# Local attention and feed-forward written out straight, and the one-token shift taken from TensorE to transfers

## The chip, the cores and the metric

The kernel runs on one core of a Trainium2 chip. The metric is the time of one execution on the device in microseconds (us); the engines are TensorE (PE, with its weight loads PEld), VectorE (DVE), ScalarE (ACT), GpSimd (POOL) and SyncE (SP), whose only work here is to issue transfers.

## The reference, cut to what matters

Four blocks follow each other, each as `x = x + layernorm(block(layernorm(x)))`: a long convolution, a two-layer local attention with feed-forward, a causal attention and a mixture of experts. The change touches the second block alone. There `x` holds 16 batches of 512 tokens of 128 values; one tile is 128 tokens, one batch four tiles. DIM is 128, HEADS 8, and the hidden width of the feed-forward 341.

```python
def shift_token(t):
    t1, t2 = jnp.split(t, 2, axis=-1)
    t2 = jnp.pad(t2, ((0, 0), (1, 0), (0, 0)))[:, :-1]
    return jnp.concatenate([t1, t2], axis=-1)

def _layer(x, wqkv, qs, ksc, wo, lg, lb, w1, b1, w2, b2):
    h = shift_token(x)
    ...
    o = local_attention(q, k, v)
    x = x + o @ wo
    h = shift_token(x)
    mu = h.mean(-1, keepdims=True)
    var = h.var(-1, keepdims=True)
    h = (h - mu) / jnp.sqrt(var + 1e-05) * lg + lb
    h = h @ w1 + b1
    a, g = jnp.split(h, 2, axis=-1)
    h = a * jax.nn.gelu(g, approximate=False)
    x = x + h @ w2 + b2
    return x
for l in range(DEPTH):      # DEPTH = 2
    x = _layer(...)
```

So the second half of every token's 128 values is replaced by that of the token before it, at the head of each attention and of each feed-forward.

## The kernel before

The stream `S` lies in SBUF as 128 partitions (tokens of a tile) by 64 tiles by 128 values. The layers are a hardware loop, `nc.Fori(0, DEPTH)`, over two stages: `local_attention`, then `feed_forward`, each a block in which every engine has its own program and a barrier at the end. Waits between engines are on counting semaphores.

Attention runs over the 64 tiles as a software pipeline: in one slot each engine works on a tile, the tile before it and up to four further back. `run()` writes the first four slots and the last three out and puts the middle into a hardware loop of four tiles a pass, `eng.Fori(1, NB)` with 15 passes. The values that its waits compare with grow with the tile, so the engine's program computes them into registers: the rows REGISTER_ALU and ISA below, and FUSED_REGOPS in the trace. `settle()` is an own semaphore step that gathers waits ahead of an instruction.

Feed-forward runs over the 16 batches in slots: slot n takes batch n through the layer norm, batch n-1 through `w1` and the gelu, and batch n-2 through `w2`. Its loop has two batches a pass, `eng.Fori(1, NB // 2)` with 7 passes. In one slot, by engine:

- PE: four transposes (L858) of the normed batch n-1; the two shift products (L864, L866), which multiply batch n by a 128x128 shift matrix and a carry matrix into the PSUM tile `shifted`; 24 products of batch n-2 with `w2` (L874), which wait for the third `z`; then gate and value products of batch n-1 (L886, L893) in three chunks of 128, 128 and 85 columns.
- DVE: the statistics of batch n (L123 to L135), from `S` and `shifted`; the update of `S` for batch n-2 (L942, waits for `w2` and `xb`); `-mean*rstd` (L151, waits for POOL's power); `z` of chunk 0 (L950); the norm of the unshifted half (L145); `z` of chunks 1 and 2 (L950).
- POOL: the power that gives 1/sqrt(var) (L139, which waits for the update of batch n-2 and for the normed batch n-1), then `xb`, the stream plus the bias (L842).
- ACT: the transposed batch to SBUF (L914), gelu of chunks 0 and 1 (L922), the norm of the shifted half from PSUM (L158), gelu of chunk 2.
- SP: at the start of the stage the attention weights of the next layer.

`hb` is counted up by both engines that write the normed batch, `upd` by the update, `z` by each product with the gelu.

## Time and profile before

| | |
|---|---|
| median of 3 runs | 2815.87 us (2812.4 to 2817.53) |
| the profiled execution | 2813.6 us |
| span of that execution | 2811.8 us |
| mean granted TensorE clock | 0.955 |
| PE busy | 2507.7 us, 89% |
| DVE busy | 2118.3 us, 75% |
| ACT busy | 1788.9 us, 64% |
| POOL busy | 1352.6 us, 48% |

The span runs from the first to the last instruction, so 1.8 us of the profiled execution lie outside of it. By its instructions' starts it divides into the convolution (to 96.6 us), attention of layer 0 (to 711.9), feed-forward of layer 0 (to 873.8), attention of layer 1 (to 1490.8), feed-forward of layer 1 (to 1651.8) and the rest, which the change leaves as it is. Busy shares of the whole span say little about a stage; the sections below read single stretches.

### The profile page before, as it was taken

To read this page: it belongs to the slowest core of one execution; us is meant where nothing else is said; L and a number is where in the kernel's file an instruction comes from. 1 tells how busy PE (TensorE), PEld (TensorE's weight loads), DVE (VectorE), ACT (ScalarE), POOL (GpSimd) and SP (SyncE) were. 2 spreads that over 40 slices of the span, in tenths; PEclk is the share of its full clock that TensorE was granted. 3 is DMA by queue.
4 is the path that set the end of the run, shared out by engine and by line. 5 is a ranking of instruction groups with operands and counts; after the bars stand their busy time and mean duration, and the time that the engine had idled before them with its cause. 6 is when DMAs were issued, how large, how long until landed. Compare 5 with 4: busy or idle time off the path is not lost. (4 is left out here: it accounts for less than half of the span.)

```text
span 2811.8 us, 67770 instructions
## 1 busy us (share of the span) xinstructions
PE 2507.7 (89%) x21568; PEld 1553.1 (55%) x21568; DVE 2118.3 (75%) x5845; ACT 1788.9 (64%) x4219; POOL 1352.6 (48%) x1491
## 2 busy tenths in 40 slices
PE   5699999999898999999998966699999999699997
PEld 2366666666564666666665633345555555355443
DVE  7677777787575878777775666688888888288997
ACT  7777777777344777777774445446666666556665
POOL 6666565655223565666651244323333333345565
PEclk8799999999999999999999986789999999899999
DMA  4111111111001111111110003412222221000000
GB/s 118 29 27 30 27 30 27 30 27 27 17 0 25 27 30 30 27 30 27 30 27 18 0 11 96 122 54 67 65 64 62 68 67 53 2 8 12 12 16 16
DMA packets 66226, 102.40 MB, mean 36 GB/s; under 512 B 16404, under 2 KB 42576, under 8 KB 61392
## 3 DMA queue, kind: packets, MB, share of 16 engines
q1 hardware_dynamic: 65088, 100.73, 13.8%
q8 instruction: 42, 0.69, 0.1%
q10 hardware_dynamic: 1040, 0.52, 0.1%
q14 instruction: 56, 0.46, 0.1%
HBM read 49.58 MB, written 16.78 MB: 24 GB/s over the span
## 5 line engine op out<-in xcount | busy, mean ns | idle before, releaser
L547 POOL TENSOR_TENSOR rot_a<-rot_a,rot_b 128x512 f32<-128x512 f32 x256 | 326.5, 1275 | 453.5 <-DVE rot_b L735 453.5
L1450 DVE TENSOR_REDUCE maxima<-scores_a 128x1 f32<-128x512 f32 (+3 forms) x1024 | 429.9, 482 | 75.2 <-PE scores_a L1350 70.7
L1430 ACT ACTIVATE probs_t<-scores_b 128x1024 f32<-128x1024 f32 x256 | 261.6, 1022 | 228.7 <-PE scores_b L1397 228.7
L1332 POOL TENSOR_SCALAR_AFFINE_SELECT probs_t<-probs_t 128x384 f32<-128x384 f32 (+1 forms) x512 | 196.8, 409 | 398.6 <-ACT probs_t L1432 398.6
L551 POOL TENSOR_TENSOR rnorm<-sumsq,mhalf 128x16 f32<-128x16 f32 x128 | 372.8, 2913 | 14.9
L709 ACT ACTIVATE probs<-scores_ps,score_neg_max 128x128 f32<-128x128 f32 x1024 | 278.8, 384 | 79.6 <-DVE score_neg_max L754 79.6
L570 PE MATMUL qk_ps<-wq,ht 128*128 128x512 f32 x512 | 259.9, 631 | 10.8 <-issue 5.8
L754 DVE TENSOR_REDUCE score_neg_max<-scores_ps 128x8 f32<-128x1024 f32 x128 | 156.8, 1225 | 134.6 <-PE scores_ps L627 134.6
L1348 PE MATMUL scores_a<-k_stack,q_stack 96*128 96x512 bf16 (+3 forms) x1024 | 243.4, 309 | 10.1 <-PEq L1034 6.6
L584 PE MATMUL ring<-ident,qk_normed 128*128 128x128 f32 x1024 | 158.2, 278 | 48.1 <-ACT v L671 43.4
L1397 PE MATMUL scores_b<-q_stack,k_stack 128*128 128x512 bf16 (+3 forms) x1024 | 184.0, 302 | 16.2 <-ACT probs_t L1430 12.5
L1350 PE MATMUL scores_a<-mk 128*128 128x128 bf16 x1024 | 198.0, 224 | 0.0
L584 PEld LDWEIGHTS ring<-ident,qk_normed 128*128 128x128 f32 x1024 | 118.3, 141 | 142.6 <-issue 115.7
L734 DVE TENSOR_TENSOR rot_a<-qk_ps,rot_scaled 128x512 f32<-128x512 f32 x256 | 175.9, 687 | 27.1 <-ACT squares L667 8.0
L1363 PE MATMUL o_t_quad<-probs_t,values_quad 128*32 128x512 f32 (+3 forms) x2048 | 177.2, 441 | 4.0 <-POOL probs_t L1332 4.0
L667 ACT ACTIVATE squares<-qk_ps 128x512 f32<-128x512 f32 x256 | 157.6, 618 | 28.3 <-PE qk_ps L570 20.5
L735 DVE TENSOR_TENSOR rot_b<-qk_ps,rot_scaled 128x512 f32<-128x512 f32 x256 | 174.1, 680 | 0.0
L1821 DVE SCALAR_TENSOR_TENSOR acc<-experts,gates,acc 128x128 f32<-128x128 f32 x576 | 160.2, 342 | 13.8 <-PE experts L1646 13.6
L776 DVE TENSOR_TENSOR qk_normed<-rot_a,rnorm 128x1024 f32<-128x1024 f32 x128 | 155.6, 1216 | 9.3 <-POOL rot_a L547 9.3
L742 DVE TENSOR_REDUCE sumsq<-squares 128x8 f32<-128x512 f32 x256 | 162.4, 676 | 0.0
L694 ACT ACTIVATE probs_t<-ring 128x512 f32<-128x512 f32 x256 | 139.1, 594 | 35.5 <-PE ring L612 35.5
L1397 PEld LDWEIGHTS scores_b<-q_stack,k_stack 128*128 128x128 bf16 x1024 | 84.7, 98 | 136.0 <-ACT probs_t L1432 38.1
(199 smaller groups left out, 6126.0 us busy)
## 6 DMA issues: line engine op xcount, KB each, us to landing
vx<-v SPq DMA_DIRECT2D x256, 130.0 KB, 2.3
q_stack<-qk_split SPq DMA_DIRECT2D x96, 192.0 KB
k_stack<-qk_split SPq DMA_DIRECT2D x96, 192.0 KB
qk_split<-qk_parts SPq DMA_DIRECT2D x16, 768.0 KB, 3.7
out_dram<-out SPq DMA_DIRECT2D x16, 256.0 KB, 2.3
wq<-in_L_ffn_wqkv SPq DMA_DIRECT2D x3, 768.0 KB, 4.6
q_stack<-neg_max_parts SPq DMA_DIRECT2D x96, 8.0 KB, 2.3
w_routed<-in_L_ffn_Wr SPq DMA_DIRECT2D x1, 1024.0 KB, 5.3
```

The source lines that it names most:

```text
L547: pool.tensor_tensor(A1[:, io], A1[:, io], A2[:, io], ALU.add).then_inc(q["radd"].sem, 1)
L551: pool.tensor_tensor(rn[:, :], ss[:, :], mhalf[:, :], ALU.pow).then_inc(q["rn"].sem, 1)
L570: last = pe.matmul(QK[:, k * INNER:(k + 1) * INNER], HT[:, (t - 1) % TB * P:((t - 1) % TB + 1) * P], wq[:, k * INNER:(k + 1) * INNER], sta ...
L584: last = pe.transpose(R[1 - k][:, p * P:(p + 1) * P], QKN[:, k * INNER + p * P:k * INNER + (p + 1) * P], ident[:, :])
L709: last = act.activation(PP[:, j, :], SCH[:, j, :], ACT.Exp, bias=mx[:, j:j + 1])
L1332: pool.affine_select(diag, diag, [[0, n_], [1, P]], ALU.is_ge, 0.0, base=0, channel_multiplier=-1).then_inc(cut.sem, 1)
L1348: pe.matmul(o, q[0:MAXR, hh, i * P:(i + 1) * P], k[0:MAXR, hh, 0:(i + 1) * P], start=True, stop=False, skip_group_check=True)
L1350: last = pe.matmul(o[:, i * P:], mk[:, 5, :], mk[:, 3, :], start=False, stop=True, skip_group_check=True)
L1363: last = pe.matmul(OP[CW * c:CW * (c + 1), j * P:], VS[u][:, j, c, :], PT[u][c][:, OFT[j]:OFT[j] + (TB - j) * P], start=(j == 0), stop=(j ...
L1397: last = pe.matmul(o, k[0:FULL, hh, j * P:(j + 1) * P], q[0:FULL, hh, j * P:], start=True, stop=True)
L1430: act.activation(PT[u][c][:, 0:1024], B[:, 0:1024], ACT.Exp).then_inc(ex.sem, 1)
L1450: last = dve.tensor_reduce(MX[g][:, hh % GH, i:i + 1], A[:, OFF[i]:OFF[i] + (i + 1) * P], AX, ALU.max)
```

## The change

The three loops (layers, attention's tiles, feed-forward's batches) become Python loops that write every slot out, so that each wait compares with a constant; the calls of `settle()` in these stages and in the norm go. The two shift products per batch become two SBUF-to-SBUF transfers on SP's queue into `SHB[u]`, two buffers in turn: one of 127 partitions with four runs of 64 values each, and a small one of three runs that carries the last token of a tile to the next. Batches 0 and 1 are issued at the end of attention, after the stream's update (`xadd`); batch b at once when batch b-2 is normed (`hb`). Statistics and ACT's norm read `SHB[u]` in SBUF in place of `shifted` in PSUM. The load of the next layer's attention weights moves from the start of feed-forward to behind the shift transfers, and is not issued in the last layer. The two loads of the shift matrices, 64 KB each, go from the convolution stage; a small memset per buffer comes.

```diff
+            def shift_batch(sp, b, u):
+
+                half = D // 2
+                sp.dma_start(SHB[u][1:P, :, :], S[0:P - 1, bass.ds(b * TB, TB), half:D])\
+                  .then_inc(sems_f["shd"][u].sem, 16)
+                sp.dma_start(SHB[u][0:1, 1:TB, :], S[P - 1:P, bass.ds(b * TB, TB - 1), half:D])\
+                  .then_inc(sems_f["shd"][u].sem, 16)
...
-            with nc.Fori(0, DEPTH) as L:
-                local_attention(nc, L, sb, ps, steps, sems_a, env)
-                feed_forward(nc, L, sb, ps, steps, sems_f, env)
+            for L in range(DEPTH):
...
+                local_attention(nc, L, sbl, psl, steps, sems_a, env)
+                feed_forward(nc, L, sbl, psl, steps, sems_f, env)
...
-            for t in range(TB):
-                one(0, t, t)
-            with eng.Fori(1, NB) as b:
-                for t in range(TB):
-                    one(b, t)
-            for t in range(LAST):
-                one(NB, t, NT + t)
+            for n in range(NT + LAST):
+                one(n // TB, n % TB, n)
...
                 run(sp, slot)
+                for b in range(2):
+                    sp.wait_ge(q["xadd"].sem, q["xadd"].at(num(b, TB - 1)))
+                    env["shift_batch"](sp, b, b)
...
-            for n in range(2):
-                one(0, n, n)
-            with eng.Fori(1, NB // 2) as g:
-                for u in range(2):
-                    one(g, u)
-            for n in range(2):
-                one(NB // 2, n, NB + n)
+            for n in range(NB + 2):
+                slot(n, n % 2, lambda k: 0 <= n - k < NB)
...
-                env["load_attention"](sp, env["DEPTH"] - 1 - L)
-                sp.wait_ge(env["sems_a"]["w_in"].sem, (L + 2) * (16 * 8))
-                settle(sp, ready)
+                def slot(b, u, has):
+                    if has(0) and has(2):
+                        sp.wait_ge(q["hb"].sem, q["hb"].at(base + b - 2))
+                        env["shift_batch"](sp, b, u)
+                run(sp, slot)
+                if L + 1 < env["DEPTH"]:
+                    env["load_attention"](sp, L + 1)
+                    sp.wait_ge(env["sems_a"]["w_in"].sem, (L + 2) * (16 * 8))
...
-                    if has(0):
-
-                        if has(1):
-                            pe.wait_ge(q["hb"].sem, q["hb"].at(n - 1))
-                        pe.matmul(SH[:, :, :], shiftm[:, 0, :], S[:, bass.ds(b * TB, TB), HALF:D],
-                                  start=True, stop=False, skip_group_check=True)
-                        pe.matmul(SH[:, 1:TB, :], shiftm[:, 1, :], S[:, bass.ds(b * TB, TB - 1), HALF:D],
-                                  start=False, stop=True, skip_group_check=True).then_inc(q["sh"].sem, 1)
...
-                        ln.apply_act(act, n, lambda t: [HB[:, t, HALF:D]], lambda t: [SH[:, t, :]])\
+                        ln.apply_act(act, n, lambda t: [HB[:, t, HALF:D]], lambda t: [SHB[u][:, t, :]])\
...
-                    pieces = lambda t: [S[:, b * TB + t, 0:HALF], SH[:, t, :]]
+                    pieces = lambda t: [S[:, b * TB + t, 0:HALF], SHB[u][:, t, :]]
                     if has(0):
-                        dve.wait_ge(q["sh"].sem, q["sh"].at(n))
+                        dve.wait_ge(q["shd"][u].sem, (n - u) * 16 + 32)
                         ln.stats(dve, n, pieces)
```

On POOL, one slot of the feed-forward loop of before (names: `ffn_ln_rs` is the power's result, `x_b` the stream plus bias) reads:

```order
L840 ISA [waits ffn_upd]
L138 ISA [waits ffn_hb]
L139 TENSOR_TENSOR ffn_ln_rs<-ffn_ln_ve,mhalf 128x4 [waits ffn_ln_var]
L842 ISA
L842 TENSOR_TENSOR x_b_0<-S,b 128x512
```

and the same place of the change, from the slot of batch 0 to that of batch 2, the first of the former loop:

```order
L839 TENSOR_TENSOR x_b_0_0<-S,b 128x512
L137 TENSOR_TENSOR ffn_ln_rs<-ffn_ln_ve,mhalf 128x4 [waits ffn_ln_var,ffn_hb]
L839 TENSOR_TENSOR x_b_1_0<-S,b 128x512
L137 TENSOR_TENSOR ffn_ln_rs<-ffn_ln_ve,mhalf 128x4 [waits ffn_ln_var,ffn_hb,ffn_upd]
L839 TENSOR_TENSOR x_b_0_0<-S,b 128x512
```

The register operations that carried the waits for `upd` and `hb` are gone; the power itself carries the last named wait, `upd`, and the others stand ahead of it.

On PE, the feed-forward slot of before from the transposes to the first product with `w2`:

```order
L854 ISA
L858 MATMUL h_t_ps<-ident,h_normed 128x128 [waits ffn_ht,ffn_hb]
L858 MATMUL h_t_ps<-ident,h_normed 128x128 x3
L864 ISA [waits ffn_hb]
L864 MATMUL shifted<-S,shift 128x256
L866 MATMUL shifted<-S,shift 128x192
L869 ISA
L874 MATMUL ffn_out<-w,z_0 128x128 [waits ffn_upd,ffn_z]
```

and of the change, where the transposes are followed by the products at once:

```order
L880 MATMUL a_ps_0<-h_t,w 85x512 [waits ffn_z]
L855 MATMUL h_t_ps<-ident,h_normed 128x128 [waits ffn_ht,ffn_hb]
L855 MATMUL h_t_ps<-ident,h_normed 128x128 x3
L863 MATMUL ffn_out<-w,z_0_0 128x128 [waits ffn_upd,ffn_z]
L863 MATMUL ffn_out<-w,z_1_0 128x128
```

The products with `w2` wait for the same two semaphores as before; what stood between is gone.

On PE, the end of a pass of the attention loop of before, from the last product with the values to the first with `wq` of the next pass:

```order
L654 MATMUL o_ps<-vx,probs_t 64x65
L494 REGISTER_ALU
L494 COMPARE_AND_BRANCH
L562 REGISTER_ALU
L564 REGISTER_ALU [waits att_ht]
L567 ISA [waits att_xadd]
L570 MATMUL qk_ps<-wq,ht 128x512 [waits att_rot,att_sq]
```

and the same place of the change:

```order
L654 MATMUL o_ps<-v,probs_t 64x65
L655 MATMUL o_ps<-vx_0,probs_t 64x65
L573 MATMUL qk_ps<-wq,ht 128x512 [waits att_rot,att_sq,att_xadd,att_ht]
L573 MATMUL qk_ps<-wq,ht 128x512 [waits att_sq,att_rot]
L578 MATMUL ring_0<-wq,ht 128x512 [waits att_ept]
```

The branch and three register operations between the two products are gone.

On SP, the end of attention and the start of feed-forward in the change (`vx` is a copy of the values that attention needs):

```order
L534 DMA vx_0<-v 64x520
L213 DMA s_shifted<-S 127x4x64 [waits att_xadd]
L215 DMA s_shifted<-S 1x3x64
L213 DMA s_shifted<-S 127x4x64 [waits att_xadd]
L215 DMA s_shifted<-S 1x3x64
L521 UNCONDITIONAL_BRANCH
L814 UNCONDITIONAL_BRANCH [waits barrier_Pool_Activation_PE_DVE_SP_release]
L213 DMA s_shifted<-S 127x4x64 [waits ffn_hb]
```

Four transfers are issued ahead of the barrier, and two more per batch behind it, each pair behind a wait for `hb`.

## Rows read from the trace of the kernel before

**Rows 1.** Waits of PE, 200 to 600 us: us in total, times, longest.
```profile
PE ring L584 <- ACT v L671: 14.7, 43, 0.3
PE qk_ps L570 <- issue: 2.2, 11, 0.2
```

**Rows 2.** Line L754 in four stretches: ns min/median/max, first and last start.
```profile
L754 DVE TENSOR_REDUCE score_neg_max<-scores_ps x57: 1224/1225/1225, 132.3 to 653.7; 128x8 f32<-128x1024 f32 x57
...
L754 DVE TENSOR_REDUCE score_neg_max<-scores_ps x4: 1224/1225/1225, 393.0 to 420.8; 128x8 f32<-128x1024 f32 x4
...
L754 DVE TENSOR_REDUCE score_neg_max<-scores_ps x1: 1225/1225/1225, 115.4 to 115.4; 128x8 f32<-128x1024 f32 x1
...
L754 DVE TENSOR_REDUCE score_neg_max<-scores_ps x1: 1225/1225/1225, 895.0 to 895.0; 128x8 f32<-128x1024 f32 x1
```

**Rows 3.** Timeline at two stage ends: start us, us, work [idle before <-releaser].
```profile
95.95 0.48 ACT L321 ACTIVATE S<-X,stat_shift,stat_rstd 128x128 f32<-128x128 f32 x1
...
871.27 1.61 PE L874 MATMUL ffn_out<-w,z 85*128 85x128 f32 x13
...
872.92 0.69 DVE L942 TENSOR_TENSOR S<-ffn_out,x_b 128x512 f32<-128x512 f32 x1 [3.04 <-PE ffn_out L874]
```

**Rows 4.** Line L942, 740 to 856 us: first and last start.
```profile
L942 DVE TENSOR_TENSOR S<-ffn_out,x_b x13: 691/692/693, 742.3 to 854.8; 128x512 f32 x13
```

**Rows 5.** Timeline of one feed-forward slot, 779 to 786.2 us.
```profile
778.84 0.72 PE L874 MATMUL ffn_out<-w,z 128*128 128x128 f32 x5
...
779.82 0.69 DVE L942 TENSOR_TENSOR S<-ffn_out,x_b 128x512 f32 x1 [0.89 <-PE ffn_out L874]
...
780.77 1.02 POOL L139 TENSOR_TENSOR ffn_ln_rs<-ffn_ln_ve,mhalf 128x4 f32<-128x4 f32 x1 [7.11 <-DVE S L942]
...
781.83 1.23 DVE L151 SCALAR_TENSOR_TENSOR ffn_ln_sh<-ffn_ln_mv,ffn_ln_rs 128x4 f32<-128x4 f32 x1 [1.32 <-POOL ffn_ln_rs L139]
...
783.10 1.29 ACT L158 ACTIVATE h_normed<-shifted,ffn_ln_sh,ffn_ln_rs 128x64 f32<-128x64 f32 x4 [0.16 <-DVE ffn_ln_sh L151]
...
784.27 0.68 ACT L922 ACTIVATE gelu<-g_ps,b 85x512 f32<-85x512 f32 x1
784.53 1.40 DVE L950 SCALAR_TENSOR_TENSOR z<-a_ps,b,gelu 128x512 f32<-128x512 f32 x2
...
784.77 0.60 PE L858 MATMUL h_t_ps<-ident,h_normed 128*128 128x128 f32 x4
...
785.20 0.60 PE L864 MATMUL shifted<-S,shift 128*128 x2
...
785.99 0.49 PE L874 MATMUL ffn_out<-w,z 128*128 128x128 f32 x2
```

**Rows 6.** Timeline of the last slot's PE, which has no shift products.
```profile
861.00 0.38 PE L874 MATMUL ffn_out<-w,z 128*128 128x128 f32 x1 [0.62 <-DVE z L950]
```

**Rows 7.** Timeline of attention, 402 to 409 us, DVE and POOL.
```profile
407.30 0.68 DVE L735 TENSOR_TENSOR rot_b<-qk_ps,rot_scaled 128x512 f32<-128x512 f32 x1
...
408.06 1.28 POOL L547 TENSOR_TENSOR rot_a<-rot_a,rot_b 128x512 f32<-128x512 f32 x1 [3.39 <-DVE rot_b L735]
```

**Rows 8.** Timeline of the start of feed-forward, layer 0.
```profile
714.14 0.23 DVE L123 BATCH_NORM_STATS2 ffn_ln_st<-S 128x6 f32<-128x64 f32 x1 [2.46 <-PE shifted L866]
```

**Rows 9.** Groups of ACT by form, 0 to 97 us: busy us, mean ns.
```profile
L321 ACT ACTIVATE conv_in<-X,stat_shift,stat_rstd 128x128 f32<-128x128 f32 x64 | 27.0, 534 | 12.8 <-POOL stat_shift L362 10.0 <-PE conv_out L437 2.7
L321 ACT ACTIVATE conv_normed<-conv_out,stat_shift,stat_rstd 128x128 f32<-128x128 f32 x64 | 24.6, 501 | 7.3 <-POOL stat_shift L362 7.3
```

**Rows 10.** Transfers in 101.85:102.2, 2504.3:2504.9, 1860.05:1860.28: packets, MB, share of 16 engines.
```profile
q1 hardware_dynamic: 67, 0.03, 32.2%
...
q1 hardware_dynamic: 335, 0.17, 90.7%
...
q1 hardware_dynamic: 48, 0.01, 18.6%
...
q_stack<-neg_max_parts SPq DMA_DIRECT2D x2, 8.0 KB, 1.9
```

**Rows 11.** SP's last issues in attention, layer 0.
```profile
687.20 1.10 SPq L532 DMA_DIRECT2D vx<-v  x2
```

More of the change, by code:

```diff
@@ L119, in pieces_stats @@
             def pieces_stats(self, dve, pieces):
-                settle(dve, ready)
                 for t in range(TB):
@@ L127, in aggregate @@
                 dve.wait_ge(self.done.sem, self.done.at(n, 1))
-                settle(dve, ready)
                 for t in range(TB):
@@ L180, in program @@
             rot_in = steps("rot_in")
-            shiftm = sb("shift", [P, 2, P], ctx=layers)
-            shift_in = steps("shift_in")
+            SHB = [sb(f"s_shifted{u}", [P, TB, D // 2], ctx=layers) for u in range(2)]
             VN = [sb(f"v{t}", [P, HEADS, DH + 1], ctx=layers) for t in range(TB)]
@@ L227, in program, with sbl, psl @@
             env = dict(locals())
-            with nc.Fori(0, DEPTH) as L:
-                local_attention(nc, L, sb, ps, steps, sems_a, env)
-                feed_forward(nc, L, sb, ps, steps, sems_f, env)
+            for L in range(DEPTH):
+                def sbl(name, *shape, **where):
+                    return sb(f"{name}_{L}", *shape, **where)
+                def psl(name, *shape):
+                    return ps(f"{name}_{L}", *shape)
+                local_attention(nc, L, sbl, psl, steps, sems_a, env)
+                feed_forward(nc, L, sbl, psl, steps, sems_f, env)
         env = dict(locals())
@@ L238, in conv_stage @@
         env[k] for k in ("NB", "X", "S", "x", "filt", "ident", "mk", "mhalf", "ready"))
-    masks, rot, rotc, shiftm, VN, KEYS, HT = (
-        env[k] for k in ("masks", "rot", "rotc", "shiftm", "VN", "KT", "HT"))
+    masks, rot, rotc, SHB, VN, KEYS, HT = (
+        env[k] for k in ("masks", "rot", "rotc", "SHB", "VN", "KT", "HT"))
     D2, bat, wat = (env[k] for k in ("D2", "bat", "wat"))
@@ L260, in conv_stage @@
         consts, hank_in = steps("constants"), steps("hankel_in")
-        rot_in, shift_in = env["rot_in"], env["shift_in"]
+        rot_in = env["rot_in"]
         x_in = [steps(f"x_in{j}") for j in range(len(LOADS))]
@@ L294, in _ @@
                 sp.dma_start(rotc[:, :, :, :], rot).then_inc(rot_in.sem, 16)
-                for k in range(2):
-                    sp.dma_start(shiftm[:, k, :], masks[2 + k]).then_inc(shift_in.sem, 16)
                 env["load_attention"](sp, 0)
@@ L308, in _ @@
                 sp.wait_ge(rot_in.sem, 16)
-                sp.wait_ge(shift_in.sem, 32)
             @block.scalar
@@ L379, in _ @@
                 dve.memset(HT[:, 0:1], 0.0)
+                for a in SHB:
+                    dve.memset(a[0:1, 0, :], 0.0)
                 for s in SLOTS:
@@ L487, in run, with one @@
         def run(eng, slot):
-            def one(b, t, n=None):
-                has = lambda k: n is None or 0 <= n - k < NT
+            def one(b, t, n):
+                has = lambda k: 0 <= n - k < NT
                 slot(b, t, lambda k: num(*back(b, t, k, TB)) if k <= TB else num(*back(b - 1, t, k - TB, TB)), has)
-            for t in range(TB):
-                one(0, t, t)
-            with eng.Fori(1, NB) as b:
-                for t in range(TB):
-                    one(b, t)
-            for t in range(LAST):
-                one(NB, t, NT + t)
+            for n in range(NT + LAST):
+                one(n // TB, n % TB, n)
         USES = [("v", 1, 0, "ev", 1), ("q", 2, 1, "eq", 1), ("k", 2, 0, "ek", 1), ("p0", 3, 1, "ept", 1),
@@ L526, in slot @@
                         sp.wait_ge(q["ev"].sem, q["ev"].at(item(1)))
-                        settle(sp, ready)
                         if has(5):
                             sp.wait_ge(q["pv"].sem, q["pv"].at(item(5)))
-                        settle(sp, ready)
                         for lo, src in ((0, VN[t1]), (WIN, VN[(t1 - 1) % TB])):
@@ L540, in slot @@
                             pool.wait_ge(q["hps"].sem, q["hps"].at(item(2)))
-                        settle(pool, ready)
                         pool.tensor_copy(xst[t % 2][:, :], S[:, b * TB + t, :]).then_inc(q["xst"].sem, 1)
@@ L568, in slot @@
                                 pe.wait_ge(q["sq"].sem, q["sq"].at(item(2), k + 1))
-                                settle(pe, ready)
                             last = pe.matmul(QK[:, k * INNER:(k + 1) * INNER], HT[:, (t - 1) % TB * P:((t - 1) % TB + 1) * P],
@@ L598, in slot @@
                             pe.wait_ge(q["ex"].sem, q["ex"].at(item(3)))
-                            settle(pe, ready)
                         for half, own_mask in ((0, 1 if t2 == 0 else 0), (1, 2)):
@@ L616, in slot @@
                         pe.wait_ge(q["ek"].sem, q["ek"].at(item(2)))
-                        settle(pe, ready)
                         for p in range(NG):
@@ L706, in slot @@
                                 act.wait_ge(q["pt"].sem, q["pt"].at(item(3), k + 1))
-                            settle(act, ready)
                             for j in range(4 * k, 4 * k + 4):
@@ L783, in ffn_sems @@
 def ffn_sems(steps, Norm, ctx):
-    per = dict(w_in=1, sh=1, hb=2, tp=1, ht=1, g=3, a=3, ge=3, z=3, w2=1, xb=1, upd=1)
+    per = dict(w_in=1, hb=2, tp=1, ht=1, g=3, a=3, ge=3, z=3, w2=1, xb=1, upd=1)
     made = {k: steps("ffn_" + k, v) for k, v in per.items()}
     made["ln"] = Norm("ffn_ln", ctx, 2, on_act=True)
+    made["shd"] = [steps(f"ffn_shifted{u}") for u in range(2)]
     return made
 def feed_forward(nc, L, sb, ps, steps, q, env):
-    NB, S, ident, shiftm, CH, HID, ready = (env[k] for k in ("NB", "S", "ident", "shiftm", "CH", "HID", "ready"))
+    NB, S, ident, SHB, CH, HID, ready = (env[k] for k in ("NB", "S", "ident", "SHB", "CH", "HID", "ready"))
     ln = q["ln"]
@@ L801, in feed_forward @@
         XB = [sb(f"x_b2_{u}", [P, TB, D], ctx=ctx) for u in range(2)]
-        SH = ps("shifted", [P, TB, HALF], ctx)
         TP = ps("h_t_ps", [P, SEQ], ctx)
@@ L809, in run @@
         def run(eng, slot):
-            def one(g, u, n=None):
-                has = lambda k: n is None or 0 <= n - k < NB
-                slot(g * 2 + u, u, has)
-            for n in range(2):
-                one(0, n, n)
-            with eng.Fori(1, NB // 2) as g:
-                for u in range(2):
-                    one(g, u)
-            for n in range(2):
-                one(NB // 2, n, NB + n)
+            for n in range(NB + 2):
+                slot(n, n % 2, lambda k: 0 <= n - k < NB)
         with nc.Block() as block:
@@ L841, in slot @@
                         ln.power(pool, n)
-                        pool.tensor_tensor(XB[u][:, :, :], S[:, bass.ds(b * TB, TB), :],
+                        pool.tensor_tensor(XB[u][:, :, :], S[:, b * TB:(b + 1) * TB, :],
                                            b2t[:, :].unsqueeze(1).to_broadcast([P, TB, D]), ALU.add)\
@@ L884, in slot @@
                                 pe.wait_ge(q["ge"].sem, q["ge"].at(n - 2, 2 if c == 1 else 3))
-                            settle(pe, ready)
                             pe.matmul(GP[c % 2][0:m, :], w1t[:, HID + c * P:HID + c * P + m], HF[:, :],
@@ L891, in slot @@
                                 pe.wait_ge(q["z"].sem, q["z"].at(n - 2, 2 if c == 1 else 3))
-                            settle(pe, ready)
                             pe.matmul(AP_[c % 2][0:m, :], w1t[:, c * P:c * P + m], HF[:, :],
@@ L941, in slot @@
                         dve.wait_ge(q["xb"].sem, q["xb"].at(n - 2))
-                        dve.tensor_tensor(S[:, bass.ds((b - 2) * TB, TB), :], OB[:, :, :], XB[u][:, :, :], ALU.add)\
+                        dve.tensor_tensor(S[:, (b - 2) * TB:(b - 1) * TB, :], OB[:, :, :], XB[u][:, :, :], ALU.add)\
                             .then_inc(q["upd"].sem, 1)
```

1 line of the change is left out of this document (removed).

## The prediction

> **What bounds the kernel now.** The change touches attention and feed-forward alone, so I leave the page's busy shares aside and ask of each of the two stages which wait ends last in its steady state.
>
> In attention I read the waits of PE over 400 us [rows 1]: 14.7 us for one transpose that waits for ACT, 0.34 us in each of 43 tiles, and 2.2 us "issue" ahead of L570, 0.20 us eleven times. PE is otherwise back to back, so PE sets the pace. Eleven times in 43 tiles is once per pass of four tiles. The starts of L754, which DVE runs once a tile, say the same from the other side [rows 2]: four tiles inside a pass start 27.8 us apart in all, 9.25 us a tile, while 57 tiles over 14 turns of the loop take 521.4 us, which is 3.4 us more than 56 x 9.25. The turn of the loop costs about 0.24 us.
>
> In feed-forward, 12 slots take 112.5 us [rows 4], 9.375 us each. PE looks full there, but its busy time is no proof: matmul ends are modelled. So I follow one slot from the end of the products with `w2` [rows 5]: 778.84 + 0.72 = 779.56; DVE's update starts at 779.82 (hop 0.26) and ends at 780.51; POOL's power starts at 780.77 (hop 0.26) and ends at 781.79; L151 runs from 781.83 to 783.06; then z(0), the norm and z(1), z(2) follow on DVE without a gap up to 785.93; the next products with `w2` start at 785.99. The loop closes over DVE and POOL, not over PE. The proof is the last slot, which has no shift products: there PE waits 0.62 us for `z` [rows 6]. With the shift products, the same 0.62 us lie between the end of the transposes (784.77 + 0.60 = 785.37) and 785.99. The shift products fill a wait.
>
> **The change part by part.**
>
> *Turns of the attention loop.* Gone: 14 x 0.24 = 3.4 us a layer, **6.8 us**. The chain inside a tile keeps its instructions and waits; 9.25 us stays.
>
> *Turn of the layer loop.* The last work before attention of layer 0 ends at 95.95 + 0.48 = 96.43, that before layer 1 at 872.92 + 0.69 = 873.61 [rows 3]; the first L754 follow at 115.4 and 895.0 [rows 2], after 19.0 and 21.4 us. The difference, **2.4 us**, is what the turn costs there; 2 to 3 as bounds, since the two starts differ in what they load.
>
> *The shift products in the steady state.* 785.20 to 785.99, 0.78 us a slot [rows 5], cost nothing now, because z(2) covers them. Taking them away gains nothing by itself; without that cover it would be 0.78 us x 28 slots, 22 us.
>
> *The hops of the chain.* Both 0.26 us hops pass register operations that hold the wait. In the change the update holds the wait for `w2` itself, and the power that for `upd`. The same two hops, held by the instruction itself, stand in the trace: the last update starts at 872.92, after products that end at 871.27 + 1.61 = 872.88 [rows 3], 0.04 us; POOL's L547 starts at 408.06, after DVE's 407.30 + 0.68 = 407.98 [rows 7], 0.08 us. So each hop can lose 0.15 to 0.22 us, 0.33 to 0.40 together.
>
> Against it: what is late next is gelu of chunk 2 on ACT, which ends at 784.95, while z(2), half of the 1.40 us that begin at 784.53, wants it at about 785.2. That is 0.25 us to spare. ACT's norm ahead of it now reads SBUF: L321 from SBUF takes 534 ns, from PSUM 501 [rows 9], 33 ns x 4 = 0.13 us. The wait of this norm for L151 moves from the instruction to a step ahead of it, which I put at 0.1 us, half of the hop's loss. Spare 0.25 less 0.23 leaves the chain its gain of 0.33 less the part that ACT does not follow (0.05 to 0.1). I take 0.26 us a slot, between 0 and 0.40: 14 slots x 2 layers x 0.26 = **7.3 us**.
>
> *Start of feed-forward.* DVE's first statistics start 2.46 us after its last work, because they wait for the shift products [rows 8]. With the transfer landed they can start with the stage, about 2 us earlier; in the second slot the products no longer stand ahead of the first gate product, at the slow start some 0.4 us more. Per layer 1.5 to 3; **4.5 us** for both. The cover is this: SP's last issue in attention ends at 687.20 + 1.10 = 688.3 [rows 11], and the statistics of batch 0 would start about 24 us later, those of batch 1 later still.
>
> *The transfers.* SP does nothing else in feed-forward. The load of the next weights queues behind the last pair, which waits for `hb` of batch 13, some three slots before the stage ends. So only the landing matters. Batch b may be issued when b-2 is normed, just before the transposes of its slot (784.77). DVE comes to the statistics of b one slot after z(2), 785.93 + 9.375 = 795.31, and stands idle 0.89 us ahead of the update [rows 5]: 10.5 + 0.9 us, less two periods' shortening of 0.26, is a cover of about 10.9 us.
>
> The price: a transfer does not always spread over 16 engines. In the first stretch of [rows 10] the 85-row chunk of `w2` arrives, 512 bytes a row, and keeps 32.2% of the engines busy, 5 of 16; the 128-row store of the second stretch keeps 90.7%. 85 is 5 x 17; 127 has no divisor up to 16, so I count the shift transfer, 127 x 4 = 508 runs of 256 bytes, on one engine. A run of 256 bytes from SBUF to SBUF: 18.6% of 16 engines over 0.23 us are 685 ns for 48 packets, 32 of 256 bytes and 16 that signal: 14 ns each if both kinds cost alike, 21 ns if a signal costs nothing. I take 17. So 508 x 17 = 8.6 us; with the 1.9 us that the small transfer took to land, 10.5 us, or 2.4 us if it did spread. Both are below 10.9, the first by little.
>
> By the Trainium skill, DMA: Bandwidth & Descriptors, "Why a DMA increments its semaphore by 16 and not by 1", a transfer uses the largest number of engines up to 16 that divides the slowest dimension on both sides, and 127 partitions give 1. By that rule the trace's five engines for 85 rows agree, and the shift takes the 10.5 us.
>
> *Small things.* The loads of the shift matrices and the memsets stand in the convolution, off its path; that the last layer no longer reloads weights frees nothing that waits.
>
> Sum: 6.8 + 2.4 + 7.3 + 4.5 = 21.0 us off the profiled execution's 2813.6, 2792.6. The median of the runs shown is 2.3 us above that execution; I give 2793.
>
> **The rivals.**
>
> *The shift lands late, and the kernel is slower.* Place: the statistics of batch b, two slots after `hb` of b-2. The loop over two slots lasts the landing plus the rest, so each us beyond 10.9 lengthens every slot by half: 14 us in 28 slots. The gain of 21.0 is lost at 1.5 us too late, a landing of 12.4 us or (12.4 - 1.9) / 508 = 21 ns a run, the upper bound above. At the price of 512-byte runs, 32.2% x 16 x 350 ns / 67 = 27 ns [rows 10], it lands after 15.6 us: +66, about 2858. For it: one engine has never carried 508 runs here, and the margin is 0.4 us. Against it: these ns are an engine's whole time for a packet, and packets that queue up may overlap. That it is late at all 0.14, enough to be slower 0.09.
>
> *PE was the bound after all.* Then the removed 0.78 us count in full, 28 x 0.78 = 22 in place of 7.3: 2778. PE's wait in the slot without these products speaks against it [rows 6]. 0.08.
>
> *The chain gains nothing:* ACT's norm with its slower source and later wait makes z(2) late by what the hops gave. 2813.6 - 13.7 = 2800. The spare of 0.25 us against 0.23 makes it possible. 0.16.
>
> *Straight code does not arrive in time.* All engines now run code that is fetched once and never again. For it nothing but the amount; against it the first tiles of attention, written out before too. If it stalls a tile by 0.2 us, the loop's gain is gone and the time is about 2806 to 2815. 0.06.
>
> **Numbers.** Forecast 0.56, late shift 0.14, chain without gain 0.16, PE bound 0.08, code 0.06. A difference of 0.2%, 5.6 us, is about what a measurement of this kernel can tell from none. Faster: 0.56 + 0.08 + 0.16 + 0.05 of the late shift + 0.01 = 0.86; same 0.04; slower 0.10. The forecast's own range is 2784 to 2800 (chain 0 to 0.40 us a slot, start 3 to 6, layer 2 to 3.8). For 8 in 10 it reaches down to the PE bound and up over the code's stall: 2777 to 2812.
>
> **What would show it.** Right: L754 every 9.25 us without a longer step; the update's period 9.0 to 9.2; the update 0.05 to 0.1 us behind the products' end, the power likewise behind the update; first statistics about 0.4 us after the stage's start; no DVE wait for the shift's transfer in the steady state; landing near 10 us. Wrong: a DVE wait for the transfer ahead of the statistics in every slot, a period above 9.4, or PE without any wait for `z`.

## The result, and the profile after

The changed kernel takes 2788.37 us in the median (2787.75 to 2789.71, 4 runs), the kernel before 2814.47 us in the runs beside it (2812.4 to 2817.53): ratio 0.9907, interval 0.989 to 0.9924, so 0.9% less and clear of the noise. The profiled execution took 2787.75 us with a span of 2786.0 us, against 2813.6 and 2811.8.

The two views that bound the stages before, taken again after the change. First the starts of L754 over the same 57 tiles, and PE's waits from 200 to 600 us, which answer to [rows 1, 2]:

```profile
L754 DVE TENSOR_REDUCE score_neg_max<-scores_ps x57: 1224/1225/1225, 129.9 to 647.8; 128x8 f32<-128x1024 f32 x57
...
PE ring L587 <- ACT v L672: 15.0, 44, 0.3
```

The 57 tiles take 517.9 us in place of 521.4, which is 9.25 us for each of the 56 steps. No step of these is longer, and the wait of PE for "issue" is gone from the list. What bounds a tile, PE with its one wait for ACT, is as before.

The updates of the feed-forward (L942 is now L929), and one slot from the end of the products with `w2`, which answer to [rows 4, 5]:

```profile
L929 DVE TENSOR_TENSOR S<-ffn_out,x_b x13: 692/692/693, 742.5 to 851.1; 128x512 f32<-128x512 f32 x13
...
768.73 0.83 PE L863 MATMUL ffn_out<-w,z 128*128 128x128 f32 x6
769.60 0.69 DVE L929 TENSOR_TENSOR S<-ffn_out,x_b 128x512 f32<-128x512 f32 x1 [1.35 <-PE ffn_out L863]
770.38 1.02 POOL L137 TENSOR_TENSOR ffn_ln_rs<-ffn_ln_ve,mhalf 128x4 f32<-128x4 f32 x1 [6.78 <-DVE S L929]
771.37 1.29 POOL L839 TENSOR_TENSOR x_b<-S,b 128x512 f32<-128x512 f32 x1
771.43 1.25 DVE L149 SCALAR_TENSOR_TENSOR ffn_ln_sh<-ffn_ln_mv,ffn_ln_rs 128x4 f32<-128x4 f32 x1 [1.13 <-POOL ffn_ln_rs L137]
772.77 1.43 ACT L156 ACTIVATE h_normed<-s_shifted,ffn_ln_sh,ffn_ln_rs 128x64 f32<-128x64 f32 x4
774.11 0.67 ACT L909 ACTIVATE gelu<-g_ps,b 85x512 f32<-85x512 f32 x1
774.15 1.47 DVE L937 SCALAR_TENSOR_TENSOR z<-a_ps,b,gelu 128x512 f32<-128x512 f32 x2
774.56 0.60 PE L855 MATMUL h_t_ps<-ident,h_normed 128*128 128x128 f32 x4
775.55 0.21 DVE L122 BATCH_NORM_STATS2 ffn_ln_st<-S 128x6 f32<-128x64 f32 x1
775.68 0.49 PE L863 MATMUL ffn_out<-w,z 128*128 128x128 f32 x2 [0.52 <-DVE z L937]
```

Twelve slots take 108.6 us, 9.05 each, in place of 112.5. The products end at 768.73 + 0.83 = 769.56 and the update starts 0.04 us later; it ends at 770.29 and the power starts 0.09 us later. Both hops were 0.26 us. PE now waits for `z` where the shift products stood, and the statistics follow z(2) without a wait for the transfer. Behind them DVE stands idle for 1.35 us ahead of the update, 0.89 before.

SP's issues of one batch (SPq: time that the issue holds SP's queue), and what the transfer's packets took of 16 engines (packets, MB, share) from 776 to 779 us:

```profile
774.26 0.71 SPq L213 DMA_DIRECT2D s_shifted<-S  x1
775.01 6.45 SPq L215 DMA_DIRECT2D s_shifted<-S  x1
...
q1 hardware_dynamic: 199, 0.05, 7.6%
```

One engine of 16 is 6.25%, so the 7.6% fits one engine whose packets overlap a little. The 508 runs follow each other on it every 14.1 ns, from 775.62 to 783.05 with what signals: 8.8 us after the issue. The statistics of that batch start at 784.60, 1.55 us later.

The first statistics of the feed-forward, in layer 0 and layer 1, which answer to [rows 8]:

```profile
705.54 0.23 DVE L122 BATCH_NORM_STATS2 ffn_ln_st<-S 128x6 f32<-128x64 f32 x1 [0.39 <-PEq L521]
...
1470.11 0.23 DVE L122 BATCH_NORM_STATS2 ffn_ln_st<-S 128x6 f32<-128x64 f32 x1 [0.39 <-PEq L521]
```

Where the 25.7 us of the span went, between markers that both traces have (L321 of [rows 3] is the last norm):

| stretch | before | after | difference |
|---|---|---|---|
| convolution, to its last norm | 96.4 | 95.7 | -0.7 |
| to the first L754, layer 0 | 19.0 | 17.5 | -1.5 |
| to the first statistics of feed-forward 0 | 598.8 | 592.4 | -6.4 |
| to the last update of feed-forward 0 | 158.8 | 154.5 | -4.3 |
| to the first L754, layer 1 | 22.1 | 16.9 | -5.1 |
| to the first statistics of feed-forward 1 | 597.2 | 593.2 | -4.1 |
| to the last update of feed-forward 1 | 158.7 | 154.5 | -4.2 |
| the rest | 1160.9 | 1161.5 | +0.6 |

### The profile page after: what moved, and what is told of

Read it like the earlier page. It is cut to its first block and busy times, and to the rows that moved or that the text cites. A ratio compares the mean times of both kernels' runs of the same rounds, so it can differ in the third digit from the quotient of the medians.

```text
span 2786.0 us, 63322 instructions
## 1 busy us (share of the span) xinstructions
PE 2463.8 (88%) x21354; PEld 1532.4 (55%) x21440; DVE 2105.9 (76%) x5847; ACT 1783.9 (64%) x4218; POOL 1353.5 (49%) x1491
## 5 line engine op out<-in xcount | busy, mean ns | idle before, releaser
L754 DVE TENSOR_REDUCE score_neg_max<-scores_ps 128x8 f32<-128x1024 f32 x128 | 156.8, 1225 | 140.8 <-PE scores_ps L628 140.8
L1384 PE MATMUL scores_b<-q_stack,k_stack 128*128 128x256 bf16 (+3 forms) x938 | 164.0, 294 | 29.0 <-ACT probs_t L1419 10.2
L1725 ACT ACTIVATE products<-experts_act,gates 128x128 f32<-128x128 f32 x384 | 109.2, 373 | 77.7 <-PE experts_act L1643 77.7
```

## The experiments

The theory from here on: the gain comes from waits on constants (turns and hops), and the transfers are worth next to nothing, because the products that they replace stood under z(2). The rival: TensorE's 0.78 us a slot were on the path, and the transfers give them back.

**e1, the products back.** The kernel after with the shift products of before on PE and no shift transfers.

```diff
-                        sp.wait_ge(q["hb"].sem, q["hb"].at(base + b - 2))
-                        env["shift_batch"](sp, b, u)
...
+                        pe.matmul(SH[:, :, :], shiftm[:, 0, :], S[:, b * TB:(b + 1) * TB, HALF:D], ...
+                        pe.matmul(SH[:, 1:TB, :], shiftm[:, 1, :], S[:, b * TB:(b + 1) * TB - 1, HALF:D], ...
```

> The change with the two shift products back on PE and no shift transfers; all waits stay constants, all code straight. Theory (the shorter hops on DVE and POOL give the gain of feed-forward; the products alone cost little): the update's period lands between the change's 9.05 and 9.25 us, since 0.78 us of products meet 0.5 us that PE now waits for z; the start of feed-forward loses about 2 us in each layer; total about 2795 to 2800. Rival (taking the products off PE gave the gain): period back at 9.37, total 2801 or more.

Measured: 2789.96 us (2785.7 to 2791.46), ratio 0.992 [0.9904, 0.9937]. This can't be told from the change itself. The updates, and PE's only wait for `z` from 745 to 850 us:

```profile
L923 DVE TENSOR_TENSOR S<-ffn_out,x_b x13: 691/692/693, 742.8 to 851.0; 128x512 f32<-128x512 f32 x13
...
PE ffn_out L857 <- DVE z L931: 0.4, 1, 0.4
```

108.2 / 12 = 9.02 us a slot, even 0.03 less than with the transfers. My expectation of some cost was wrong: in the slot there is none. But the second row shows how near it is. That one wait is of the last slots, which have no products; in all others PE goes from one product to the next without a gap. An empty list of waits alone proves little, since PE's was empty over this stretch before the change too; but e10 below shortens the chains beside PE and comes to the same 9.02 us. So PE's own work with the shift products is 9.02 us a slot. It had 0.35 us to spare in the slot of 9.375, and the shorter hops use up just that.

**e2, the transfers alone.** The kernel before with its loops and `settle()`, and the transfers in place of the products (the reverse of e1's edit, made in the kernel before).

> The kernel before with the shift by transfers in place of products, all hardware loops and register waits kept. Theory: period stays at 9.37 us (to 9.5, since ACT now reads SBUF), the start of feed-forward gains up to 2 us a layer; total 2810 to 2816 against 2814.5. Rival: period 9.05, total about 2801.

Measured: 2811.42 us (2808.11 to 2813.26), ratio 0.9996 [0.9986, 1.0005]: no difference. Twelve updates start from 740.7 to 843.6 us, 9.355 apart; PE waits for `z`, which it did not before:

```profile
L951 DVE TENSOR_TENSOR S<-ffn_out,x_b x12: 692/692/693, 740.7 to 843.6; 128x512 f32 x12
...
PE ffn_out L883 <- DVE z L959: 7.0, 11, 0.6
```

The start of feed-forward does gain, as expected: DVE stands idle for 0.64 us ahead of the first statistics, in place of 2.46 in layer 0 and 1.63 in layer 1. In the whole time this can't be told from the noise.

e1 and e2 together settle it: the written-out code without the transfers takes 22.6 us off the 2812.58 us that the kernel before took beside these runs, the transfers without the written-out code 1.2 us, which the interval can't tell from nothing.

**e3, attention's tile loop back; e4, the layers alone written out.** e3 is the kernel after with the loop of 15 passes, and its `settle()`, in attention; e4 is the kernel before with the layer loop alone as a Python loop.

```diff
 e3
-            for n in range(NT + LAST):
-                one(n // TB, n % TB, n)
+            with eng.Fori(1, NB) as b:
+                for t in range(TB):
+                    one(b, t)
 e4
-            with nc.Fori(0, DEPTH) as L:
+            for L in range(DEPTH):
```

> The change with attention's loop of four tiles a pass and its register waits back; layers and feed-forward stay straight. Theory (a turn of the loop costs 0.24 us of PE): one long step of 9.49 us in four tiles again, 14 turns a layer, +6.8 to 7.2 us, total about 2795.5. Rival (the gain in attention came from elsewhere): steps of 9.25 us throughout, total 2788 to 2790.

> The kernel before with only the loop over the layers written out; tile and batch loops, register waits of these loops and shift products stay. Theory: the turn of the layer loop is worth 2.4 to 3 us, and the table load of ACT at the head of the first attention goes or moves, which is worth up to 2 us more; total 2810 to 2812. Rival: the turn costs nothing that is not hidden, 2814.5.

Measured: e3 2794.09 us (2791.24 to 2796.53), ratio 0.9934 [0.9918, 0.9951]; e4 2807.29 us (2804.19 to 2809.3), ratio 0.9978 [0.9968, 0.9987]. The starts of L754 in e3 and then e4, over the same 57 tiles:

```profile
L766 DVE TENSOR_REDUCE score_neg_max<-scores_ps x57: 1224/1225/1225, 130.9 to 650.4; 128x8 f32<-128x1024 f32 x57
```

```profile
L759 DVE TENSOR_REDUCE score_neg_max<-scores_ps x57: 1224/1225/1225, 132.5 to 652.0; 128x8 f32<-128x1024 f32 x57
```

Both take 519.5 us. So a turn costs (519.5 - 517.9) / 14 = 0.12 us once the layer is a constant, where I had expected 0.24, and 0.25 us where the layer is a register as well (521.4). About half of the turn's price, and of the attention term, goes with the layer loop. The other 0.12 us hold the branch, the tile loop's registers and `settle()`, which no run takes apart. e4 is 2.7 us faster than its theory's 2810, because I had not counted that the turns of both layers get cheaper too, by 1.8 and 1.6 us.

**e7, the hops back.** The kernel after with `settle()` again ahead of POOL's power and DVE's update.

```diff
+                        settle(pool, ready)
+                        settle(dve, ready)
```

> The change with one semaphore step of the engine itself put between the waits and the instruction at two places of feed-forward: ahead of POOL's power and ahead of DVE's update; nothing else. Theory (the two hops are the gain of 0.33 us a slot): the update starts again about 0.2 us or more after the products' end, the power likewise after the update, and the period goes from 9.05 back to 9.25 to 9.4; total 2794 to 2798. Rival (the gain came from the register operations elsewhere): 9.05, 2788.

Measured in a single run: 2796.57 us. The updates, and the two hops in one slot:

```profile
L931 DVE TENSOR_TENSOR S<-ffn_out,x_b x13: 691/692/692, 741.8 to 853.6; 128x512 f32<-128x512 f32 x13
...
777.74 1.17 PE L864 MATMUL ffn_out<-w,z 128*128 128x128 f32 x9
...
779.09 0.69 DVE L931 TENSOR_TENSOR S<-ffn_out,x_b 128x512 f32<-128x512 f32 x1 [1.50 <-PE ffn_out L864]
779.98 1.02 POOL L137 TENSOR_TENSOR ffn_ln_rs<-ffn_ln_ve,mhalf 128x4 f32<-128x4 f32 x1 [7.04 <-DVE S L931]
```

9.32 us a slot; the hops are 779.09 - 778.91 = 0.18 and 779.98 - 779.78 = 0.20. So two waits in steps of their own cost 0.27 us a slot though they compare with constants, and only 0.055 of the 0.325 us are left for the registers and the rest of the rewriting. This is the term, shown by itself.

**e5, every transfer twice; e6, the transfer spread.** e5 issues each 127-row transfer a second time, into a buffer that nothing reads; e6 cuts it into 112 rows and 15 rows.

```diff
 e6
-                sp.dma_start(SHB[u][1:P, :, :], S[0:P - 1, ...
+                for lo, hi in ((0, 112), (112, P - 1)):
+                    sp.dma_start(SHB[u][lo + 1:hi + 1, :, :], S[lo:hi, ...
```

> The change with a second 127-partition transfer of the same size into a spare buffer ahead of every shift transfer (the spare is read by nobody). Theory (one transfer is 508 runs in a row on one transfer engine, 14.1 ns each, landing 8.8 us after its issue, hidden by about 1.5 us): two of them keep that engine busy for 14.3 us a batch, more than a slot, so the update's period goes to 14.3 to 15 us and the total to about 2940. If only the landing counted and not the engine's throughput: a landing near 16 us, period about 11.4, total about 2854. Rival (the transfers spread or are far from the edge): 9.05 us, 2788.

> The kernel after the change, the 127-row transfer split into one of 112 rows (a count that 16 divides) and one of 15 rows. Theory (the 508 runs stand on one DMA engine because 127 has no divisor up to 16, and the landing is hidden): the rows' runs spread over 16 and 15 engines and land 2 to 3 us after the issue in place of 8.8, the time stays within 0.2% of the change (2783 to 2794 us), and SP's last small issue no longer takes 6.4 us. Rival 1 (the landing still costs something, for instance at the first slots): 2782 us or less. Rival 2 (three issues a batch or 508 short runs on all engines disturb other transfers): 2794 us or more.

Measured: e5 2962.66 us in a single run; e6 2790.38 us (2789.25 to 2794.33), ratio 0.9915 [0.99, 0.993]. First the updates of e5, what DVE waits for from 745 to 850 us, and the first statistics; then e6: SP's issues of one batch, and the packets from 775.6 to 777 us.

```profile
L940 DVE TENSOR_TENSOR S<-ffn_out,x_b x9: 691/691/693, 751.7 to 867.8; 128x512 f32<-128x512 f32 x9
...
DVE ffn_ln_st L122 <- DMA s_shifted<-S: 45.2, 7, 6.8
...
713.25 0.23 DVE L122 BATCH_NORM_STATS2 ffn_ln_st<-S 128x6 f32<-128x64 f32 x1 [6.98 <-PEq L529]
```

```profile
774.52 1.58 SPq L214 DMA_DIRECT2D s_shifted<-S  x2
776.14 0.74 SPq L216 DMA_DIRECT2D s_shifted<-S  x1
...
q1 hardware_dynamic: 539, 0.13, 45.0%
```

In e5 the slot is 14.5 us long: 2 x 508 runs x 14.1 ns are 14.3 us, so the one engine sets the pace, and the rival of the late shift is real. The whole time is 22 us above the theory's 2940. Part of that stands at the start of the stage, where the others wait until SP is done with its issues: 6.98 us ahead of the first statistics, 0.39 in the change. In the change two margins cover the landing, the 1.55 us above and the 1.35 us that DVE then stands idle ahead of the update. So by these rows a later landing begins to cost at about 2.9 us; that is an estimate, and no run tried it.

In e6 the packets end at 777.57, 3.05 us after the issue, and the time does not move: a landing that is hidden is worth nothing when it is made shorter.

**e8 to e10, what bounds the slot now.** e8 moves POOL's wait for `upd` from the power to `x_b` behind it. e9 has, beside that, ACT's norm of the shifted half ahead of gelu 1 in place of gelu 2. e10 is e9 with the products of e1.

```diff
 e8
                         if has(0):
-                        if has(2):
-                            pool.wait_ge(q["upd"].sem, q["upd"].at(n - 2))
                             ... power ...
+                        if has(2):
+                            pool.wait_ge(q["upd"].sem, q["upd"].at(n - 2))
 e9
-                            if c == 1 and has(0):
+                            if c == 0 and has(0):
```

> The change with POOL's power put ahead of its wait for the update, which then stands between the power and the sum with the bias. The chain loses the power and its hop, 1.1 us, and perhaps L149's wait beside POOL, 1 us. Theory (what is late next is ACT: gelu 1, norm of the shifted half, gelu 2 stand in this order and gelu 1 waits for PE): the period falls by 0.1 us or less, to 8.95 to 9.05, total 2785 to 2789. Rival (DVE and POOL alone set the slot): period 8.4, PE's own work, total 2770.

> As the run with the early power, and ACT's norm of the shifted half ahead of gelu 1 in place of behind it. Theory: now nothing but PE is left, 4 transposes, 24 products with w2 and 12 gate and value products, 8.4 us; period 8.4 to 8.6, total 2770 to 2776. Rival (DVE's own work or the landing of the shift transfer is next): period 8.8 or more, 2781 or more.

> The kernel of e9 (period 8.94 us) with the two shift products back on PE behind the transposes and without the transfers. In e9, PE's transposes end about 0.4 us ahead of z(2), so 0.78 us of products no longer fit under it. Theory (the products are free only as far as z(2) covers them, and in the faster loop they cover 0.4 of 0.78 us): period 9.2 to 9.35 us, time 2793 to 2800 us. Rival (the products are free in this schedule too, as in e1): period 8.9 to 9.0 us, time 2785 to 2790 us.

Measured: e8 2788.41 us (2786.88 to 2791.44), ratio 0.9914 [0.9897, 0.993], 9.04 us a slot; e9 2786.98 us (2784.08 to 2789.45), ratio 0.9902 [0.9885, 0.9918], 8.94 us; e10 2792.5 us (2791.17 to 2793.01), ratio 0.9923 [0.9909, 0.9936], 9.02 us. The updates of e8, e9 and e10:

```profile
L929 DVE TENSOR_TENSOR S<-ffn_out,x_b x13: 691/691/692, 741.7 to 850.2; 128x512 f32<-128x512 f32 x13
...
L929 DVE TENSOR_TENSOR S<-ffn_out,x_b x13: 692/692/693, 740.8 to 848.1; 128x512 f32<-128x512 f32 x13
...
L923 DVE TENSOR_TENSOR S<-ffn_out,x_b x13: 691/692/692, 742.2 to 850.4; 128x512 f32<-128x512 f32 x13
```

A slot of e8, then of e9, then the products of e10 up to those with `w2`:

```profile
767.61 1.02 POOL L137 TENSOR_TENSOR ffn_ln_rs<-ffn_ln_ve,mhalf 128x4 f32<-128x4 f32 x1 [5.79 <-DVE ffn_ln_ve L133]
...
769.43 0.15 DVE L149 SCALAR_TENSOR_TENSOR ffn_ln_sh<-ffn_ln_mv,ffn_ln_rs 128x4 f32<-128x4 f32 x1
...
774.09 0.75 DVE L937 SCALAR_TENSOR_TENSOR z<-a_ps,b,gelu 85x512 f32<-85x512 f32 x1 [1.07 <-ACT gelu L909]
```

```profile
771.71 1.02 PE L880 MATMUL a_ps<-h_t,w 128*85 128x512 f32 x2
772.57 0.60 PE L855 MATMUL h_t_ps<-ident,h_normed 128*128 128x128 f32 x4
773.57 2.94 PE L863 MATMUL ffn_out<-w,z 128*128 128x128 f32 x24 [0.40 <-DVE z L937]
...
772.77 0.75 DVE L937 SCALAR_TENSOR_TENSOR z<-a_ps,b,gelu 85x512 f32<-85x512 f32 x1 [0.86 <-PE a_ps L880]
```

```profile
774.24 0.60 PE L841 MATMUL h_t_ps<-ident,h_normed 128*128 128x128 f32 x4
...
775.43 2.84 PE L857 MATMUL ffn_out<-w,z 128*128 128x128 f32 x24
```

e8 takes the power and L149 off the loop, 2.1 us of DVE's waiting and work, and gains nothing: the last gelu on ACT is as late as before, and z(2) waits for it. e9 takes that away as well and gains 0.1 us a slot, where I had expected 0.5: what is left is PE's own order, the third value product (772.73 by its modelled end), z(2) at 772.77, `w2` at 773.57. In e10 the products stand in that gap again and the slot is 9.02 us, PE's full work as in e1. I had expected 9.2 or more: I had taken the 0.40 us of wait for all of PE's spare time, but it is counted from the modelled end of the transposes, and the 24 products behind a wait take 2.94 us, those without one 2.84. From the transposes' start to that of the products with `w2` it is 1.00 us in e9 and 1.19 in e10. So the transfers are worth 0.08 to 0.09 us a slot in this order, 2 to 3 us in 28 slots, and nothing in the order of the change. (The whole times of e9 and e10 are 5.5 us apart; the intervals of their ratios overlap.) e9 is the fastest of the kernels here by its median, but its interval covers the change's.

## Why the prediction was right

**The sum: right in its mechanism, and near by some luck.** 21.0 us were forecast, 26.1 came in the medians and 25.7 in the span. The terms that the stages show are the turns (7.0), the feed-forward behind its first statistics (8.5) and its start (3.3): 18.8 us, where 6.8, 7.3 and 4.5 make 18.6. That they agree so well is luck, for the start came out smaller by about what the chain came out larger. The other 6.9 us, of which 2.4 were forecast, lie in the heads and ends of the stages, which are read below and stay in part unexplained. The stated range, 2784 to 2800, is 2 us lower than its own bounds give (2813.6 less 27.8, and less 11.8: 2786 to 2802); the measured median lies in both.

**What bounds the slot: right, and narrower than it said.** "The loop closes over DVE and POOL, not over PE" holds: e2 takes 0.78 us of PE's work away and gains 0.02 us a slot. The margin is not the one that [rows 5, 6] suggest, where the products just fill 0.62 us of wait. PE's full slot is 9.02 us (e1), so 0.35 us of the 9.375 were to spare, in places that no row of PE's waits names, as the 1.04 us from a gate product's start at 782.83 to the value product's at 783.87, where 0.86 is usual; and the products were free only down to a slot of 9.02.

**Hops: the right mechanism, sized a little low.** 0.26 us a slot was taken of a possible 0.40, 0.325 came: 9.1 us for 28 slots, or 8.5 by the whole stages, in place of 7.3. What I feared from ACT came as computed: its norm reads SBUF and takes 1.43 us in place of 1.29. But gelu 2 ends at 774.78 and z(2) is free to begin at 774.88, so 0.10 us of ACT's spare time are left, and the chain keeps its gain. The rival "the chain gains nothing" had the right engine, for e8 shows ACT as what is next, but ACT would have had to be another 0.10 us later to cost anything, and more than 0.4 us later to take the whole gain.

**Turns of the attention loop: right.** 6.8 us predicted, 7.0 measured, 3.5 a layer. e3 and e4 add what the price consists of.

**Turn of the layer loop, 2.4 us: the size came, its meaning did not.** Between the last update of layer 0 and the first L754 of layer 1, 5.1 us are gone, of which the next step gives 2.3 back. ACT's load of a function table stood ahead of this L754 before (the first row, of the kernel before) and now stands behind it, ahead of the first exponential (the second, of the change):

```profile
874.37 1.28 ACT L699 ACT_TABLE_LOAD   x1 [5.40 <-PEq L821]
```

```profile
877.76 1.28 ACT L709 ACT_TABLE_LOAD   x1
```

Net about 3. But e4, which removes the layer loop alone, gains only 0.8 us from that update to the third L754 (869.22 to 907.46, before 872.92 to 911.96). So most of the difference of the two heads, which I read as the turn, is something else. The eight kernels with the change's code in this head take between 34.8 (e1) and 38.3 us (e10) from that update to the third L754, the change itself 36.1, the kernel before 39.0: the stretch moves by more than the term without any edit to it. The granted clock moves between 0.50 and 1.00 in these heads, and what it does in such stretches (below) is large enough, but no run takes it apart here, and this part stays open.

**Start of the feed-forward, 4.5 us: the step that was mis-sized.** The statistics do start 0.39 us after the stage, as predicted, and DVE's idle time falls by 2.07 us in layer 0 and 1.24 in layer 1: 3.3 in all. The 2.46 us of [rows 8] were taken for the price of the products. In that stretch the granted clock had fallen, 0.77 from 707.7 to 711.7, in which PE was busy 2.48 us, and 0.50 (1.2 GHz) in the four behind it: the products lasted from 712.14 to 713.99. In e1, at 1.00, they last from 705.17 to 706.17, and the same wait is 1.42 us. The 0.4 us in the second slot did not come either. From the first statistics to the first update the change takes 18.82 us, e1 18.43: 0.22 us of the difference lie ahead of the first transposes (5.87 against 5.65 us), the rest behind. Without the products PE stands idle there, and in the four microseconds from 705.20 its granted clock is 0.66, where it is 1.00 in e1 with the products; its first two value products then take 1.77 us, 1.23 in e1. The two rows are windows of the change and of e1 (busy us and count of PE, PEld, DVE, ACT and POOL, then PEclk):

```profile
705.20:709.20 4.00, 0.00 (x0) 0.00 (x0) 2.39 (x14) 0.00 (x0) 1.73 (x2) 0.66 0.00 0
```

```profile
705.20:709.20 4.00, 0.97 (x4) 0.62 (x4) 1.72 (x13) 0.00 (x0) 0.98 (x1) 1.00 0.70 247
```

Of 1.03 us that the transfers gain at this start they lose 0.39 up to the first update, and 0.42 more by the 0.03 us a slot.

**Landing: right, with more room than thought; the price of a late one was not.** 8.8 us after the issue, not 10.5: a run takes 14.1 ns, the lower bound, which fits signals that cost an engine about as much as runs. The cover that was put at 10.9 us is 11.7 by the rows above: 10.3 up to the statistics (774.26 to 784.60) and the 1.35 us that DVE stands idle behind them. The share fits one engine, as counted from 127 rows, and e6 shows the other side: 112 and 15 rows take 45.0% of 16 engines. The Trainium skill, DMA: Bandwidth & Descriptors, "Why a DMA increments its semaphore by 16 and not by 1", gives one engine for 127 partitions and 16 for 112; both agree.

The rival priced the landing alone, half a microsecond a slot for each that it is late. e5 shows a second bound that it left out: once the engine needs longer for a batch's runs than the slot lasts, it sets the slot by itself. At the rival's 27 ns a run that would have been 508 x 27 = 13.7 us a slot and some 130 us in place of 66, and at the 21 ns at which it saw the gain just lost, 10.7 us a slot and some 45. These are estimates from the run counts and slots above.

**Small things: missed.** The head of attention 0 is 1.5 us shorter, and I had put nothing there. The table load that stood there (1.28 us at 96.89) is gone, but that is not it: it is gone in e4 too, whose head takes as long as before, and e3, with the same code for these tiles, has the short one. The nine kernels with the feed-forward written out all have the short head (17.3 to 17.5 us from the last norm to the first L754), the three with its loop the long one (18.8 to 19.0), which is hardly chance; what in them does it stays open. e4 and e3 differ in the clock of the second tile's products, 0.50 from 109.2 to 111.2 us in e4 and 0.89 from 108.8 to 110.8 in e3, as these timeline rows of e4 and then e3 show:

```profile
110.40 1.91 PE L580 MATMUL ring<-wq,ht 128*128 128x512 f32 x2
```

```profile
109.61 1.02 PE L587 MATMUL ring<-wq,ht 128*128 128x512 f32 x2
```

**The rivals.** PE as the bound would have given 2778; e1 and e2 exclude it for the kernel before, and e1 and e10 show where it would have set in, at 9.02 us a slot with the products. Straight code fetched late did not show in the steady state: each of the 56 attention steps above is 9.25 us, each of the twelve slots 9.05.

## What to carry to other kernels

Before a chain's waits are shortened, add up what the engines beside it need for a whole slot: here TensorE needed 9.02 us of 9.375, so with its shift products in place only a third of a microsecond was to be had from DVE and POOL. Work that stands under a wait (the shift products, the landing, then the power and L149) was worth nothing when it went, and each time the next engine in the row ended at nearly the same moment. A wait that has a step of its own ahead of the instruction cost about 0.13 us here even with a constant, so on the chain that closes the loop the last wait belongs on the instruction itself, whatever becomes of the loops.

## What was not expected of the hardware

**The clock differs between stretches that do the same.** In the wind-down of attention the two layers of the changed kernel run the same code. PE is busy 1.83 us of the four before, in both. The windows after that (PEclk is the third number from the end) and the last L754 of each layer:

```profile
690.00:694.00 4.00, 4.00 (x40) 3.06 (x43) 0.00 (x0) 2.54 (x5) 0.00 (x0) 0.65 0.08 20
1456.00:1460.00 4.00, 4.00 (x59) 3.23 (x56) 0.86 (x1) 2.50 (x5) 0.00 (x0) 1.00 0.10 22
...
694.57 1.23 DVE L754 TENSOR_REDUCE score_neg_max<-scores_ps 128x8 f32<-128x1024 f32 x1 [5.62 <-PE scores_ps L628]
...
1459.14 1.23 DVE L754 TENSOR_REDUCE score_neg_max<-scores_ps 128x8 f32<-128x1024 f32 x1 [4.05 <-PE scores_ps L628]
```

The step before it is 9.83 us at the lower clock and 8.27 at 2.4 GHz: 1.56 us, with the clock as the only difference that the rows show. The heads and ends of the four stages differ by such amounts from kernel to kernel, and none of it should be put down to an edit before the clock has been looked at. Why the clock fell in one layer and not in the other was not tried and stays open.

**A short issue holds SP.** The second transfer of a batch is three runs, yet its issue takes 6.45 us behind the 508 runs on one engine; in e6, behind runs on 16 engines, 0.74 us. In the slots nothing is queued behind it; the next issue comes at 783.29, 1.8 us after the hold ends. At the end of attention the same hold stands ahead of the barrier. In the change SP is through in time and waits there for 7.9 us; in e5, with twice the runs, the others wait for SP, the 6.98 us above.

**L149 takes 1.25 us or 0.15 us** for 128x4 values: 1.25 where POOL's `x_b` starts 0.06 us ahead of it, 0.15 in e8 where POOL is idle. The Trainium skill, SBUF — State Buffer, "Who interferes with whom", says that a DVE instruction with two SBUF inputs contends with a GpSimd instruction that reads SBUF; L149 has two such inputs, and the trace agrees.
